# First state-space scan: C for GpSimd through PSUM bank 5 in halves, B copied two pairs ahead into three buffers, 18 of 32 scans in halves

## The diff under test

Three buffers instead of two take the copies of B, and ScalarE copies B for s + 2 instead of s + 1 behind the exponentials of s. C for GpSimd no longer passes through banks 2 and 3: it is broadcast in halves of 512 into bank 5, the first half at the end of TensorE's list for scan s - 2, the second at the end of that for s - 1, and ScalarE copies the halves in its lists for s - 1 and s. GpSimd's nine scans are now pairs 2 and 5 of the first chunk, 0 and 4 of the second and third, and 0, 2 and 4 of the last. A scan runs in halves only where it or the one before it is one of the nine; the other 14 run in one instruction, and the exponentials are in halves only behind one of the nine.

```diff
@@ -755,7 +755,7 @@
         got_flat = got[:, :, :, :, :].rearrange("p s t k c -> p (s t k c)")
 
         log_tmps = [got_flat[:, 0:L], XN[:, 1, :]]
-        Bs = [chunk_buffer(1), chunk_buffer(2)]
+        Bs = [chunk_buffer(1), chunk_buffer(2), g[:, 0:CHUNK]]
         dBu = [chunk_buffer(8), got_flat[:, L:L + CHUNK], chunk_buffer(3)]
         dus = [chunk_buffer(0), chunk_buffer(4)]
         prodg = sb("prodg", [P, TAPS, 4, C])
@@ -1313,7 +1313,7 @@
 
 
         LAST = NCHUNK * PAIRS
-        POOL_C = ((0, 4), (0, 4), (0, 4), (0, 2, 4))
+        POOL_C = ((2, 5), (0, 4), (0, 4), (0, 2, 4))
         ON_POOL = [c * PAIRS + j for c in range(NCHUNK) for j in POOL_C[c]]
         ON_DVE = [s for s in range(LAST) if s not in ON_POOL]
 
@@ -1323,7 +1323,9 @@
             ADDED += [s - 2] if s - 2 in ON_POOL else []
         assert len(ADDED) == LAST and all(ADDED[(c + 1) * PAIRS - 1] // PAIRS == c for c in range(NCHUNK))
 
-        c_copied, pool_hc_done, half_exp, half_h = (S["mmB_ready"], 1), (S["mmB_done"], 1), (S["mmT_done"], 1), (S["mmT_ready"], 1)
+        HALVED = [s for s in range(LAST) if s in ON_POOL or s - 1 in ON_POOL]
+        half_exp, half_h = (S["mmT_done"], 1), (S["mmT_ready"], 1)
+        c_half_psum, c_half_copied, pool_hc_done = (S["rng_done"], 1), (S["mmB_ready"], 1), (S["mmB_done"], 1)
 
         def after(engine, signal, n):
 
@@ -1333,12 +1335,13 @@
 
             return ADDED.index(s) + 3
 
-        def wait_c_read(engine, s):
-
-            if s in ON_DVE:
-                engine.wait_ge(sc["hc_done"], ON_DVE.index(s) + 2)
-            else:
-                after(engine, c_copied, ON_POOL.index(s) + 1)
+        def broadcast_c_half(pe, s, h):
+
+            k, c, j = ON_POOL.index(s), s // PAIRS, s % PAIRS
+            if k or h:
+                after(pe, c_half_copied, 2 * k + h)
+            nc.tensor.matmul(PS[:, 5, :], selb[:, 1, j, :], parts[:, c * CHUNK + h * BANK:c * CHUNK + (h + 1) * BANK],
+                             start=True, stop=True).then_inc(c_half_psum[0], 1)
 
         def add_first(pe, s):
 
@@ -1358,9 +1361,9 @@
 
             for j in range(PAIRS):
                 s = c * PAIRS + j
-                if s + 1 < LAST:
-                    wait_c_read(pe, s)
-                    broadcast(pe, c, j + 1, 1, 2, None)
+                if s in ON_DVE and s != ON_DVE[-1]:
+                    k = ON_DVE.index(s)
+                    broadcast(pe, c, ON_DVE[k + 1] - c * PAIRS, 1, 2, (sc["hc_done"], k + 2))
                 if s + 3 < LAST:
                     broadcast(pe, c, j + 3, 0, 0, (sc["b_used"], s + 4))
                 if j == 0:
@@ -1369,20 +1372,27 @@
                     add_first(pe, s)
                 if j >= 2 and s - 2 in ON_POOL:
                     add_first(pe, s - 2)
+                for h in range(2):
+                    if s + 2 - h in ON_POOL:
+                        broadcast_c_half(pe, s + 2 - h, h)
                 if c == NCHUNK - 1 and j in (5, 6):
                     output_first(pe, j - 5)
 
         def copy_b(act, s):
-            act.wait_ge(sc["dbu_done"], s + 1)
+            if s >= 3:
+                act.wait_ge(sc["dbu_done"], s)
+            elif s == 2:
+                for of in (xn_in[0][1], xn_in[1][0], xn_in[1][1]):
+                    act.wait_ge(of, 16 * 4)
             act.wait_ge(sc["b_psum"], s + 1)
-            nc.scalar.activation(Bs[s % 2], banks(0, 2), ACT.Copy).then_inc(sc["b_used"], 1)
-
-        def copy_c(act, s):
+            nc.scalar.activation(Bs[s % 3], banks(0, 2), ACT.Copy).then_inc(sc["b_used"], 1)
+
+        def copy_c(act, s, h):
             k = ON_POOL.index(s)
-            act.wait_ge(sc["c_psum"], s + 1)
+            after(act, c_half_psum, 2 * k + h + 1)
             if k >= 2:
                 act.wait_ge(sc["y_done"], added(ON_POOL[k - 2]))
-            nc.scalar.activation(Cs[k % 2], banks(2, 2), ACT.Copy).then_inc(c_copied[0], 1)
+            nc.scalar.activation(Cs[k % 2][:, half(0, h)], PS[:, 5, :], ACT.Copy).then_inc(c_half_copied[0], 1)
 
         def half(first, h):
             return slice(first + h * BANK, first + (h + 1) * BANK)
@@ -1391,21 +1401,26 @@
             act.wait_ge(pr["delta_ready"], c + 1)
             for j in range(PAIRS):
                 s = c * PAIRS + j
+                if s - 1 in ON_POOL:
+                    after(act, half_h, HALVED.index(s - 1) + 1)
+                    nc.scalar.activation(PS[:, 6, :], dl[:, half(c * CHUNK, 0)], ACT.Exp, scale=negA[:, j:j + 1]).then_inc(half_exp[0], 1)
+                    act.wait_ge(sc["h_done"], s + 2)
+                    nc.scalar.activation(PS[:, 7, :], dl[:, half(c * CHUNK, 1)], ACT.Exp, scale=negA[:, j:j + 1]).then_inc(sc["exp_done"], 1)
+                else:
+                    act.wait_ge(sc["h_done"], s + 2)
+                    nc.scalar.activation(banks(6, 2), dl[:, c * CHUNK:(c + 1) * CHUNK], ACT.Exp,
+                                         scale=negA[:, j:j + 1]).then_inc(sc["exp_done"], 1)
+                if s == 0:
+                    copy_b(act, 1)
+                if s + 2 < LAST:
+                    copy_b(act, s + 2)
                 for h in range(2):
-                    if h == 0 and s:
-                        after(act, half_h, s)
-                    elif h == 1:
-                        act.wait_ge(sc["h_done"], s + 2)
-                    nc.scalar.activation(PS[:, 6 + h, :], dl[:, half(c * CHUNK, h)], ACT.Exp,
-                                         scale=negA[:, j:j + 1]).then_inc(sc["exp_done"] if h else half_exp[0], 1)
+                    if s + 1 - h in ON_POOL:
+                        copy_c(act, s + 1 - h, h)
                 if c < 2 and j == 5:
                     softplus_exp(act, c + 2)
                 if c < 2 and j == 6:
                     softplus_log(act, c + 2)
-                if s + 1 < LAST:
-                    copy_b(act, s + 1)
-                if j and s - 1 in ON_POOL:
-                    copy_c(act, s - 1)
 
         def helped_gpsimd(pool, c):
             pool.wait_ge(sc["du_done"], c + 1)
@@ -1416,11 +1431,11 @@
                     pool.wait_ge(pr["parts_ready"], NCHUNK)
                 if s > 2:
                     pool.wait_ge(sc["h_done"], s)
-                nc.gpsimd.tensor_tensor(dBu[s % 3], dus[c % 2], Bs[s % 2], ALU.mult).then_inc(sc["dbu_done"], 1)
+                nc.gpsimd.tensor_tensor(dBu[s % 3], dus[c % 2], Bs[s % 3], ALU.mult).then_inc(sc["dbu_done"], 1)
                 if j >= 2 and s - 2 in ON_POOL:
                     k = ON_POOL.index(s - 2)
                     pool.wait_ge(sc["h_done"], s + 1)
-                    after(pool, c_copied, k + 1)
+                    after(pool, c_half_copied, 2 * k + 2)
                     nc.gpsimd.tensor_tensor(Cs[k % 2], states[j - 2], Cs[k % 2], ALU.mult).then_inc(pool_hc_done[0], 1)
                 if c + 1 < NCHUNK:
                     cols = slice((c + 1) * CHUNK, (c + 2) * CHUNK)
@@ -1444,28 +1459,30 @@
                 s = c * PAIRS + j
                 v.wait_ge(sc["dbu_done"], s + 3)
                 before = states[j][:, CHUNK - 1:CHUNK] if c else carry[:, j:j + 1]
-                for h in range(2):
-                    if h:
+                if s not in HALVED:
+                    v.wait_ge(sc["exp_done"], s + 1)
+                    tell(v, nc.vector.tensor_tensor_scan(states[j], banks(6, 2), dBu[s % 3], before, ALU.mult, ALU.add), sc["h_done"], s + 3)
+                else:
+                    if s - 1 in ON_POOL:
+                        after(v, half_exp, ON_POOL.index(s - 1) + 1)
+                    else:
                         v.wait_ge(sc["exp_done"], s + 1)
-                    else:
-                        after(v, half_exp, s + 1)
-                    part = half(0, h)
-                    scanned = nc.vector.tensor_tensor_scan(states[j][:, part], PS[:, 6 + h, :], dBu[s % 3][:, part],
-                                                           states[j][:, BANK - 1:BANK] if h else before, ALU.mult, ALU.add)
-                    if h:
-                        tell(v, scanned, sc["h_done"], s + 3)
-                    else:
-                        tell(v, scanned, half_h[0], half_h[1] + s + 1)
+                    tell(v, nc.vector.tensor_tensor_scan(states[j][:, half(0, 0)], PS[:, 6, :], dBu[s % 3][:, half(0, 0)], before,
+                                                         ALU.mult, ALU.add), half_h[0], half_h[1] + HALVED.index(s) + 1)
+                    v.wait_ge(sc["exp_done"], s + 1)
+                    tell(v, nc.vector.tensor_tensor_scan(states[j][:, half(0, 1)], PS[:, 7, :], dBu[s % 3][:, half(0, 1)],
+                                                         states[j][:, BANK - 1:BANK], ALU.mult, ALU.add), sc["h_done"], s + 3)
                 if j == 0 and c:
                     gate(v, slice((c - 1) * BANK, c * BANK), c - 1)
                 if s in ON_DVE:
                     k = ON_DVE.index(s)
-                    v.wait_ge(sc["c_psum"], s + 1)
```

(4 more changed lines are left out.)

## The program it belongs to

```python
u = silu(causal_conv(xin))                      # (B, L, 64)
dt, Bm, Cm = split(u @ W_xproj.T, [2, 18])      # 16 states
delta = softplus(dt @ W_dt.T + b_dt)
A = -exp(A_log)                                 # (64, 16)
def step(h, xs):
    d_t, B_t, C_t, u_t = xs
    h = exp(d_t[..., None] * A) * h + (d_t * u_t)[..., None] * B_t[:, None, :]
    return h, einsum('bdn,bn->bd', h, C_t)
_, ys = scan(step, zeros(B, 64, 16), xs)
y = (ys + u * D) * silu(z)
```

## The kernel as it stood

| what | value |
|---|---|
| time, median of 3 runs | 957.45 us (955.61 to 957.96) |
| the profiled execution | 956.84 us, span 955.0 us |
| first scan, from VectorE's first scan to its last product | 179.11 to 304.13 us |
| busy in the whole span: PE, DVE, ACT, POOL | 742.9, 825.8, 390.2, 602.5 us |
| granted TensorE clock, 194.50 to 210.00 us, 226.50 to 242.60 us, 242.60 to 258.60 us, 258.60 to 273.70 us | 0.67, 0.79, 1.00, 0.66 |

### One profiled run, no edit

One profiled execution on the slowest core, in us unless ns is written; L12 is line 12 of the kernel. 1 busy time (PEld: TensorE's weight loads), 2 busy tenths in 40 slices (PEclk: granted clock), 3 DMA queues, 4 the chain that ended last, 5 costly groups with the idle time before them and its releaser, 6 DMA issues.

```text
span 955.0 us, 8719 instructions
## 1 busy us (share of the span) xinstructions
PE 742.9 (78%) x2526; PEld 345.8 (36%) x2527; DVE 825.8 (86%) x1204; ACT 390.2 (41%) x567; POOL 602.5 (63%) x553
## 2 busy tenths in 40 slices
PE   3445979566677896787776887858399999999996
PEld 1222323111111234443442544324345444444443
DVE  4889867888988688989998989974999999999796
ACT  1130165767674554111101121111098577767730
POOL 1100121689885277777777777777777777777774
PEclk9767989778979997557566565657588999999998
DMA  5000016000000421221221222235384655544522
GB/s 129 0 0 1 0 34 137 2 1 0 0 1 0 106 52 48 53 53 47 52 52 49 52 50 53 53 94 150 98 193 113 167 141 126 141 130 118 119 75 58
DMA packets 32789, 65.66 MB, mean 69 GB/s; under 512 B 12304, under 2 KB 13584, under 8 KB 31760
## 3 DMA queue, kind: packets, MB, share of 16 engines
q1 hardware_dynamic: 16768, 32.13, 14.4%
q0 software_dynamic: 15360, 31.49, 13.0%
q10 hardware_dynamic: 624, 1.59, 0.7%
HBM read 54.95 MB, written 3.67 MB: 61 GB/s over the span
## 4 chain that ended last, share of the span: by engine, by line
DVE 32%; PE 21%; POOL 17%; issue 11%; ACT 3%; DMA 1%; DVEq 0%; POOLq 0%; ACTq 0%
POOL got L827 14%; PE PS L1802 7%; DVE scratch L1302 6%; PE PS L863 3%; DVE PS L1299 3%; DVE scratch L1788 2%; DVE prodg L838 2%; PE PS L1585 2%; DVE G L1453 2%; PE PS L1255 2%; DVE scratch L1307 2%; DVE coef L1453 1%; PE PS L1240 1%; DMA got<-corner_table,idx_slot 1%; DVE prodg L843 1%
## 5 line engine op out<-in xcount | busy, mean ns | idle before, releaser
L827 POOL DMA_INDIRECT got<-corner_table,idx_slot x405 | 395.0, 975 | 123.4 <-issue 119.8
L1240 PE MATMUL PS<-parts,selb 96*128 96x512 bf16 (+1 forms) x256 | 103.2, 531 | 97.6 <-DVE scratch L1302 41.5
L1802 PE MATMUL PS<-scratch,UZ 128*128 128x512 f32 (+1 forms) x288 | 136.0, 623 | 2.9 <-DVE scratch L1788 2.9
L863 PE MATMUL PS<-ln_g,w 128*128 128x32 f32 x576 | 109.2, 359 | 0.0
L863 PEld LDWEIGHTS PS<-ln_g,w 128*128 128x128 f32 x576 | 106.8, 286 | 0.0
L869 ACT ACTIVATE G<-PS 128x32 f32 (+1 forms) x32 | 6.2, 195 | 230.0 <-PE PS L863 229.9
L827 POOL DMA_INDIRECT got<-corner_table,idx_all x75 | 75.4, 1006 | 34.9 <-issue 21.6
L1240 PEld LDWEIGHTS PS<-parts,selb 96*128 96x128 bf16 x256 | 21.9, 114 | 207.1 <-DVE scratch L1302 58.6
L1780 ACT ACTIVATE scratch<-UZ,knot 128x512 f32<-128x512 f32 (+1 forms) x128 | 81.6, 708 | 0.4
L1802 PEld LDWEIGHTS PS<-scratch,UZ 128*128 128x128 f32 (+1 forms) x288 | 54.3, 197 | 72.9 <-issue 51.5
L1302 DVE TENSOR_TENSOR_SCAN scratch<-scratch,carry,PS 128x1024 f32<-128x1024 f32 x32 | 75.1, 2347 | 1.1
(11 more groups left out here) (381 smaller groups left out, 1353.7 us busy)
## 6 DMA issues: line engine op xcount, KB each, us to landing
UZ<-dense_rows SPq DMA_DIRECT2D x24, 512.0 KB, 5.7
got<-corner_table,idx_slot POOLq DMA_INDIRECT x405, 3.1
UZ<-dense_rows SPq DMA_DIRECT2D x96, 64.0 KB, 2.3
XN<-ln_g SPq DMA_DIRECT2D x6, 256.0 KB, 5.2
got<-corner_table,idx_all POOLq DMA_INDIRECT x75
X<-in_x SPq DMA_DIRECT2D x4, 256.0 KB
corner_table<-scratch SPq DMA_DIRECT2D x2, 512.0 KB, 5.2
UZ<-scratch SPq DMA_DIRECT2D x4, 256.0 KB, 4.5
```

Of the source, the lines that this page charges most:

```text
L827: pool.indirect_dma_start(got[:, slot, tap, :, :].rearrange("p k c -> p (k c)"), None, tables[b], bass.IndirectOffsetOnAxis(ap=index[:, ta ...
L863: last = nc.tensor.matmul(group_psum(slot), w3[:, t, :], colgs[slot][:, t * C:t * C + C], start=False, stop=(t == n - 1))
L1240: last = nc.tensor.matmul(PS[:, first + n, :], selb[:, which, j, :], parts[:, bass.ds(i * CHUNK + n * BANK, BANK)], start=True, stop=True)
L1802: last = nc.tensor.matmul(PS[:, n % 4, :], steps[rows, j, :, :].rearrange("p b c -> p (b c)"), ramps[k][rows, j, :], start=(j == 0), stop= ...
```

## Measured

The edit cost 1.1% of the run time.

The changed kernel takes 968.32 us (median of 4 runs, 967.57 to 969.54) against 957.71 us of the kernel before beside it: a ratio of 1.0112, 95% interval 1.0086 to 1.0137, so 10.6 us slower.

The account below looks back on a forecast made before the run. VectorE was taken to bound the first scan: 111 us without new waits, plus 12 for halves of C and 2 for softplus gave 125, as before, with 3 more for the low clock; 960 us predicted, range 951 to 967.

Parts of the forecast that it names:

- the likeliest side named: Whole kernel: slower than the kernel before, chance 0.43, against 0.30 for within 0.3% and 0.27 for faster.
- a forecast 111 us without new waits: First scan, bound by VectorE: about 111 us if the change brought no new waits.
- The waits of before: First scan: VectorE's waits for GpSimd's B products and late C broadcasts, 14 us, most of which should end.
- the single place: Half of C at TensorE's list end: VectorE's next scan about 1.4 us late, second half costing about 1.1.
- the exponential of 1024: ScalarE in the first scan: exponentials of 1024, 1.14 us, just fit under VectorE's product with C.
- the copy of B two scans ahead: First scan: B two pairs ahead, with banks 2 and 3 free, should end most of the 14 us of waits.
- the halves at 12 us: First scan: nine places where a late half of C delays ScalarE's next exponential, about 12 us together.
- the softplus at 2: ScalarE: the softplus of later chunks stands behind the copies, about 2 us.
- the low clock at 3: TensorE at its lower clock level: broadcasts and adds take twice as long, 3 us more.
- the whole scans: VectorE: 14 scans in one instruction take 2.35 us instead of 2.60, saving 3.4 us in all.
- The way to the other side: TensorE stays at its upper level, halves come in time: half of 12 us and the 3 saved, about 950 us.

## Looking back

### Why the prediction was wrong

**Main cause.** The kernel got 10.6 us slower because of the order of TensorE's list. ScalarE computes in program order the exponentials that VectorE's next scan needs, and between two of them it now copies B two scans ahead and halves of C. Both wait for broadcasts that stand in TensorE's list behind VectorE's product, the halves behind the adds as well. ScalarE stood 37 us for them over the first image's 32 scans (20.6 for B, 16.6 for the halves; 2.7 and none before), and VectorE 22.1 us for exponentials. With the order of TensorE's list alone changed, B ahead of C and the halves ahead of the adds, VectorE waited 4.0 us and the kernel took 951.5 us instead of 968.3, 5.4 less than the kernel before beside it.

**Right.** The direction, slower, was the likeliest side named. VectorE bounds the first scan: a forecast 111 us without new waits, and 132.9 minus 22.1 is 110.8. The waits of before did end, all 12.2 us of them (the forecast had 14, which was all the time that VectorE was not busy). That a half of C at the end of TensorE's list makes the next scan late was foreseen, and the single place was read rightly with TensorE at its upper level: a start 1.4 us late where two adds stand ahead of the half, and the trace shows 1.43 and 1.42 us at such places of the second and third chunk; the exponential of 1024 took 1.12 us and fits under the product of 1.22.

**Wrong: the sum of the new waits, which put the copy of B two scans ahead at nothing.** The forecast expected that copy only to end waits. It priced the halves at 12 us, the softplus at 2 and the low clock at 3, 17 in all; 22.1 was measured. It had no term for what the earlier copy of B itself waits for. Before, ScalarE copied B for s + 1, whose broadcast was mostly done (2.7 us of waits); one scan further ahead, the broadcast is the one that TensorE issues behind VectorE's latest product (20.6 us). With the halves sent ahead, or copied without any wait, 13.7 us of VectorE's waits were left; with B broadcast ahead of C too, 4.0. So the halves at the end of the list make about 8 us of the 22, not 12, and 9.7 us, priced at nothing, went when B's broadcast stood first; the copy of B one scan ahead, as before, with the rest of the change was not tried. With 5 us more in the scans than forecast, 2.1 more ahead of them and 1.25 ahead of anything that was changed, the time, 968.3 us, fell 1.3 us above the range.

**Too small: the low clock.** TensorE at its lower level was priced at 3 us over all scans. At single places it costs 2: the wait ahead of scan 12 (pair 4 of the second chunk) was 1.43 us where the four broadcasts took 1.04 us and the add 1.08, and 3.58 us, with the same instructions, where they took 1.89 and 1.98 (in the kernel where GpSimd's second product waits for VectorE's last residual); the wait ahead of scan 5 was 2.53 us at the lower level, and 0.57 where idle broadcasts had kept TensorE at the upper one. In the changed kernel scans 2, 5, 8 and 29 had their broadcasts at the lower level, with waits of 4.07, 2.53, 2.54 and 2.80 us. The clock makes each late broadcast dearer; it is not what makes it late, as the better order left 4.0 us of waits at nearly the same mean clock (0.794 against 0.787).

**Too small: the first of GpSimd's scans.** The wait ahead of scan 2 (pair 2 of the first chunk) alone was 4.07 us, where a single place was priced at 1.1 to 1.4. TensorE ran at its lower level there, and the start of the sum with D*u (line 1248) stood ahead of the half as well:

```profile
186.24 1.86 PE L1240 MATMUL PS<-parts,selb 96*128 96x512 bf16 x4 [6.19 <-DVE scratch L1482]
...
187.90 2.79 PE L1248 MATMUL PS<-UZ,diagD 128*128 128x512 f32 x4
188.20 1.02 ACT L1388 ACTIVATE scratch<-PS 128x1024 f32<-128x1024 f32 x1 [2.21 <-PE PS L1240]
...
190.62 1.08 PE L1356 MATMUL PS<-scratch,wt 128*64 128x512 f32 x4
...
191.63 0.39 PE L1343 MATMUL PS<-parts,selb 96*128 96x512 bf16 x1
...
192.06 0.60 ACT L1395 ACTIVATE prodg<-PS 128x512 f32<-128x512 f32 x1 [2.83 <-PE PS L1343]
192.55 1.11 ACT L1411 ACTIVATE PS<-XN,negA 128x1024 f32<-128x1024 f32 x1
...
193.76 1.28 DVE L1470 TENSOR_TENSOR_SCAN G<-PS,carry,scratch 128x512 f32<-128x512 f32 x1 [4.07 <-ACT PS L1411]
```

The half went out 5.5 us behind the product that ended at 186.09. With the halves sent ahead of D*u and the adds, the wait at this place was 1.13 us.

**Too large: the whole scans.** Fourteen scans in one instruction were to save 3.4 us of VectorE's time, and its busy time over the scans fell by 1.7. Behind a product the next scan now starts 0.08 us later than before, which would take back about 1.8 us over the 22 products that a scan follows (an estimate from one such place before and one after).

**Not foreseen, and its share open.** VectorE's first scan came 2.1 us later, as its last instruction before it (line 1144) overlapped with one of GpSimd's. With one wait of GpSimd a scan earlier it started on time, and the kernel took 969.4 us: later waits took the 2 us back, most of them at scan 12, with TensorE at its lower level there. The kernel of 951.5 us still has the overlap; whether it costs anything there was not tried.

**The way to the other side** was that TensorE stays at its upper level. With sixteen idle broadcasts behind five scans the kernel took 967.7 us: the low stretches moved, VectorE's waits did not shrink. Whether a full clock throughout would bring it was not tried. The time near 950 us came by the order of TensorE's list.

### What to carry to other kernels

Here a buffer that let a copy run further ahead helped only once what it copies was also made further ahead; look in the producer's program order for what stands in front of it. On an engine that works in order, list for each instruction ahead of the critical one what it waits for, not only how long it takes: here copies of 0.6 and 1.0 us, late for their inputs, cost VectorE 22 us of waits. Where two such waits stand one behind the other, try both remedies together before judging either: alone they took off 7.3 and 4.8 us and the kernel stayed slower than before, together 16.0 us made it faster.

### What the runs showed of the hardware

VectorE's residual of line 1144 has two SBUF inputs, and GpSimd's products read SBUF. Before, GpSimd's instruction began 0.03 us ahead of VectorE's by the profile, and it was GpSimd's that took 3.44 us instead of 2.34 (the profile's spans on POOL are rough). After, GpSimd's began 0.08 us ahead, and it was VectorE's that took 3.33 us instead of 1.20: it ended 1.07 us behind the end of GpSimd's, and the second GpSimd instruction then took 3.32. The timelines of before and of after:

```profile
177.84 3.44 POOL L1419 TENSOR_TENSOR got<-scratch 128x1024 f32<-128x1024 f32 x1 [3.37 <-ACT scratch L1378]
177.87 1.20 DVE L1144 TENSOR_TENSOR parts<-scratch,parts 32x1024 bf16<-32x1024 f32 x1
```

```profile
179.04 2.34 POOL L1434 TENSOR_TENSOR got<-scratch 128x1024 f32<-128x1024 f32 x1 [3.31 <-ACT scratch L1388]
179.12 3.33 DVE L1144 TENSOR_TENSOR parts<-scratch,parts 32x1024 bf16<-32x1024 f32 x1
...
181.34 3.32 POOL L1445 TENSOR_TENSOR XN<-XN,got 128x1024 f32<-128x1024 f32 x1
```

The Trainium skill's page "SBUF — State Buffer", section "Who interferes with whom", says that a VectorE instruction with two SBUF inputs contends with a GpSimd one that reads SBUF, and that the order of issue, not the shape of the operation, decides who blocks. The trace agrees that one of the two is held up until the other is nearly done, with 2.1 us for VectorE on the wrong side of a near tie. Which of them came first the profile's starts do not tell here: GpSimd's is the earlier in both, by 0.03 and 0.08 us.

A scan of 1024 is 0.25 us shorter than two of 512 (2.35 us against 2.60), but only part of it is gained: in the kernel after, the next scan begins 1.22 us after the start of the product (226.95 to 228.17 us), with an exponential of 1.12 us that began together with the product just ended; before, with the first half's exponential already done (it ended at 287.16), it was 1.14 us (287.79 to 288.93 us). That the scan waits for the end of this exponential fits these times and was not tried.
